# The last feed-forward's normalised input is made chunk by chunk inside the projection before it

### What does this kernel compute?

```python
def _layernorm(x, axis=-1, eps=1e-05):
    m = jnp.mean(x, axis=axis, keepdims=True)
    v = jnp.var(x, axis=axis, keepdims=True)
    return (x - m) / jnp.sqrt(v + eps)
...
    # _L1_attn_ref(x, Wqkv, Wo): 16 heads of 128
    attn = jnp.einsum('bhqk,bkhd->bqhd', probs, xv).reshape(B, S, q_size)
    return attn @ Wo
...
    # _L1_ffn_ref(x, ...)
    logits = xt @ gate_w.T
    scores = jax.nn.softmax(logits.astype(jnp.float32), axis=-1)
    biased = scores + gate_b
    _, idx = jax.lax.top_k(biased, TOPK)
    weights = jnp.take_along_axis(scores, idx, axis=1).astype(x.dtype)
    dw = jnp.zeros((T, E), x.dtype).at[jnp.arange(T)[:, None], idx].add(weights)
    h = jax.nn.silu(jnp.einsum('td,eid->tei', xt, W1)) * jnp.einsum('td,eid->tei', xt, W3)
    y = jnp.einsum('tei,edi,te->td', h, W2, dw)
    z = jax.nn.silu(xt @ Ws1.T) * (xt @ Ws3.T) @ Ws2.T
    return (y + z).reshape(B, S, D)
...
    x = x + _L1_attn_ref(_layernorm(x, axis=-1), L1_attn_Wqkv, L1_attn_Wo)
    x = x + 0.5 * _L1_ffn_ref(_layernorm(x, axis=-1), ...)
    return x
```

### What does the change do?

The projection's block now also makes the input of the last feed-forward. When the four tiles of a chunk have been added to `x`, VectorE makes their scales (ScalarE the roots), VectorE and ScalarE each apply them to two of the four tiles, TensorE transposes them, and ScalarE and VectorE split the result. TensorE does the transposes of chunk c-1 between the second and the third pass of chunk c, and those of the last chunk behind all matmuls. They take two PSUM banks, and the projection's sums go round the other six (`OUTS`). The last `ffn1` leaves `NormedPieces` out and reads the pieces made ahead; the `ffn1` before it is unchanged.

```diff
--- before.py
+++ after.py
@@ -263,6 +263,97 @@
                                    self.xn[:, c * CT + j, h * P:(h + 1) * P], self.k.ident[:, :])
             ins.then_inc(self.turned, 1)
         pe.wait_ge(self.low, 2 + CHUNKS * KD)
+class PiecesAhead:
+    def __init__(self, m, k):
+        self.k = k
+        self.xn = m.sb("ahead_xn", [P, 2, CT, D])
+        self.xT = m.sb("ahead_xT", [P, 2, KD, T], F16)
+        self.mv = m.sb("ahead_mv", [P, TILES, 2])
+        self.std, self.r0, self.vr, self.half = (m.sb("ahead_" + n, [P, TILES]) for n in ("std", "r0", "vr", "half"))
+        self.steps = m.sem("ahead_steps")
+        self.stats = m.sem("ahead_stats")
+        self.var_ready = m.sem("ahead_var")
+        self.rooted = m.sem("ahead_rooted")
+        self.scaled = m.sem("ahead_scaled")
+        self.xn_dve = m.sem("ahead_xn_dve")
+        self.xn_act = m.sem("ahead_xn_act")
+        self.turned = m.sem("ahead_turned")
+        self.high = m.sem("ahead_high")
+        self.low = m.sem("ahead_low")
+    def open(self, dve, banks):
+        self.dve_steps = Steps(dve, self.steps)
+        dve.sem_inc(self.low, banks)
+    def scale(self, dve, c):
+        k, mv, r0, vr, half, s = self.k, self.mv, self.r0, self.vr, self.half, self.dve_steps
+        at = slice(c * CT, (c + 1) * CT)
+        dve.wait_ge(self.stats, c + 1)
+        for t in range(c * CT, (c + 1) * CT):
+            dve.bn_aggr(mv[:, t, :], k.bn[:, t, :]).then_inc(self.var_ready, 1)
+        dve.wait_ge(self.var_ready, (c + 1) * CT)
+        s.link(dve.tensor_scalar(vr[:, at], mv[:, at, 1], EPS, None, ALU.add))
+        dve.wait_ge(self.rooted, c + 1)
+        s.link(dve.reciprocal(r0[:, at], self.std[:, at]))
+        s.link(dve.tensor_tensor(half[:, at], r0[:, at], r0[:, at], ALU.mult))
+        s.link(dve.tensor_tensor(half[:, at], half[:, at], vr[:, at], ALU.mult))
+        s.link(dve.tensor_scalar(half[:, at], half[:, at], -0.5, 1.5, ALU.mult, ALU.add))
+        s.link(dve.tensor_tensor(k.rstd[:, at], r0[:, at], half[:, at], ALU.mult))
+        dve.scalar_tensor_tensor(out=k.shift[:, at], in0=mv[:, at, 0], scalar=-1.0, in1=k.rstd[:, at],
+                                 op0=ALU.mult, op1=ALU.mult).then_inc(self.scaled, 1)
+        dve.wait_ge(self.scaled, c + 1)
+    def apply_dve(self, dve, c):
+        k = self.k
+        if c >= 2:
+            dve.wait_ge(self.turned, (c - 1) * KD)
+        for j in range(CT // 2):
+            t = c * CT + j
+            ins = dve.tensor_scalar(self.xn[:, c % 2, j, :], k.x[:, t, :], k.rstd[:, t:t + 1], k.shift[:, t:t + 1],
+                                    ALU.mult, ALU.add)
+        ins.then_inc(self.xn_dve, 1)
+    def root(self, act, c):
+        at = slice(c * CT, (c + 1) * CT)
+        act.wait_ge(self.var_ready, (c + 1) * CT)
+        act.activation(self.std[:, at], self.mv[:, at, 1], ACT.Sqrt, bias=self.k.eps[:, 0:1]).then_inc(self.rooted, 1)
+    def apply_act(self, act, c):
+        k = self.k
+        act.wait_ge(self.scaled, c + 1)
+        if c >= 2:
+            act.wait_ge(self.turned, (c - 1) * KD)
+        for j in range(CT // 2, CT):
+            t = c * CT + j
+            ins = act.activation(self.xn[:, c % 2, j, :], k.x[:, t, :], ACT.Identity, scale=k.rstd[:, t:t + 1],
+                                 bias=k.shift[:, t:t + 1])
+        ins.then_inc(self.xn_act, 1)
+    def turn(self, pe, c, h, bank):
+        pe.wait_ge(self.xn_dve, c + 1)
+        pe.wait_ge(self.xn_act, c + 1)
+        pe.wait_ge(self.low, c * KD + h + 1)
+        for j in range(CT):
+            ins = pe.transpose(bank[:, j * P:(j + 1) * P], self.xn[:, c % 2, j, h * P:(h + 1) * P],
+                               self.k.ident[:, :])
+        ins.then_inc(self.turned, 1)
+    def make_high(self, act, c, h, bank):
+        act.wait_ge(self.turned, c * KD + h + 1)
+        act.activation(self.xT[:, 0, h, c * CHUNK:(c + 1) * CHUNK], bank, ACT.Copy).then_inc(self.high, 1)
+    def make_low(self, dve, c, h, bank):
+        at = slice(c * CHUNK, (c + 1) * CHUNK)
+        dve.wait_ge(self.high, c * KD + h + 1)
+        dve.tensor_tensor(self.xT[:, 1, h, at], bank, self.xT[:, 0, h, at], ALU.subtract).then_inc(self.low, 1)
 
 
 class Weights:
@@ -1129,7 +1220,7 @@
 LATE = 2
 
 
-def ffn1(nc, k, a, name, w13_pieces, w2_pieces, gw_pieces, prefetch=(), last=False):
+def ffn1(nc, k, a, name, w13_pieces, w2_pieces, gw_pieces, prefetch=(), last=False, made=None):
 
     with ExitStack() as stack:
         m = Core(nc, stack, name)
@@ -1154,7 +1245,8 @@
         lg_ps = m.ps("lg_ps", [P, TILES, E1])
         h_ps = m.ps("h_ps", [P, 2, 2, CHUNK])
         y_ps = m.ps("y_ps", [P, CT, D])
-        nd = NormedPieces(m, k, y_ps[:, :, :].rearrange("p (b t) d -> p b (t d)", b=2))
+        nd = None if made else NormedPieces(m, k, y_ps[:, :, :].rearrange("p (b t) d -> p b (t d)", b=2))
+        xT = made.xT if made else nd.xT
         loaded = m.sem("loaded")
         shared_set = m.sem("shared_set")
         lg_done = m.sem("lg_done")
@@ -1206,7 +1298,8 @@
             dve.sem_inc(y_used, CT)
             dve.memset(dw[:, :, E1:X1], 0.5 / W_SCALE).then_inc(shared_set, 1)
             dve.wait_ge(shared_set, 1)
-            nd.norm(dve)
+            if nd:
+                nd.norm(dve)
             dve.wait_ge(loaded, 16)
 
             def wide(ap):
@@ -1267,7 +1360,8 @@
         @block.scalar
         def _(act):
             act.sem_inc(act_ready, 2)
-            nd.make_pieces(act)
+            if nd:
+                nd.make_pieces(act)
             act.wait_ge(lg_ready, 1)
             act.activation(el[:, :, :], lg[:, :, :], ACT.Exp, scale=1 / W_SCALE).then_inc(el_ready, 1)
 
@@ -1290,12 +1384,13 @@
         @block.tensor
         def _(pe):
             pe.sem_inc(y_done, 2)
-            nd.turn(pe)
+            if nd:
+                nd.turn(pe)
 
 
             for t in range(TILES):
                 for step, (kt, px, pw) in enumerate(product(range(KD), range(2), range(2))):
-                    ins = pe.matmul(lg_ps[:, t, :], nd.xT[:, px, kt, t * P:(t + 1) * P], gw[:, pw, kt, :],
+                    ins = pe.matmul(lg_ps[:, t, :], xT[:, px, kt, t * P:(t + 1) * P], gw[:, pw, kt, :],
                                     start=(step == 0), stop=(step == KD * 4 - 1))
             ins.then_inc(lg_done, 1)
 
@@ -1305,7 +1400,7 @@
                 for n in range(2):
                     for step, (kt, (pw, px)) in enumerate(product(range(KD), PRODUCT)):
                         ins = pe.matmul(h_ps[:, t % 2, n, :], w13[:, pw, kt, e, n, :],
-                                        nd.xT[:, px, kt, c * CHUNK:(c + 1) * CHUNK], start=(step == 0),
+                                        xT[:, px, kt, c * CHUNK:(c + 1) * CHUNK], start=(step == 0),
                                         stop=(step == KD * len(PRODUCT) - 1))
                 ins.then_inc(h_done, 1)
 
@@ -2001,7 +2096,10 @@
                     weigh(H1 - 1, u, bank)
 
 
-def wo1(nc, k, a, wo_pieces, outputs):
+OUTS = 6
+def wo1(nc, k, a, wo_pieces, outputs, ahead):
 
     attT_first, first_in = outputs.first, outputs.first_in
     HB = H1 // 4
@@ -2009,7 +2107,8 @@
         m = Core(nc, stack, "wo1_")
         wo = wo_pieces.pieces[:, :, :].rearrange("p e (h c) -> p e h c", h=H1)
         attT = m.sb("attT", [P, 2, H1, 2, CHUNK], F16)
-        out_ps = m.ps("out_ps", [P, 2, CT, CHUNK])
+        out_ps = m.ps("out_ps", [P, OUTS, CHUNK])
+        turned_ps = m.ps("turned_ps", [P, KD, CHUNK])
         att_in = [[m.sem(f"att_in{b}{n}") for n in range(4)] for b in range(2)]
         done = m.sem("done")
         used = m.sem("used")
@@ -2034,34 +2133,57 @@
 
         @block.vector
         def _(dve):
-            for t in range(TILES):
-                x = k.x[:, t, :]
-                dve.wait_ge(done, t + 1)
-                dve.scalar_tensor_tensor(out=x, in0=out_ps[:, t // CT % 2, t % CT, 0:D], scalar=1 / W_SCALE, in1=x,
-                                         op0=ALU.mult, op1=ALU.add).then_inc(used, 1)
-                dve.wait_ge(used, t + 1)
-                take_stats(dve, k, t)
+            ahead.open(dve, KD)
+            for c in range(CHUNKS):
+                for t in range(c * CT, (c + 1) * CT):
+                    x = k.x[:, t, :]
+                    dve.wait_ge(done, t + 1)
+                    dve.scalar_tensor_tensor(out=x, in0=out_ps[:, t % OUTS, 0:D], scalar=1 / W_SCALE, in1=x,
+                                             op0=ALU.mult, op1=ALU.add).then_inc(used, 1)
+                    dve.wait_ge(used, t + 1)
+                    ins = take_stats(dve, k, t)
+                ins.then_inc(ahead.stats, 1)
+                ahead.scale(dve, c)
+                ahead.apply_dve(dve, c)
+                for h in range(KD):
+                    ahead.make_low(dve, c, h, turned_ps[:, h, :])
+        @block.scalar
+        def _(act):
+            for c in range(CHUNKS):
+                ahead.root(act, c)
+                ahead.apply_act(act, c)
```

(20 more changed lines are left out.)

### What does the profiler show before the change?

How to read it: one execution, slowest core, us unless ns; L and a number is a source line. 1 busy time by engine, 2 the same in 40 slices (tenths; PEclk the granted TensorE clock), 3 DMA queues, 4 the chain that set the end, 5 groups by cost and what they waited for, 6 DMA issues and landing times. The chain is left out here.

```text
span 2151.9 us, 44111 instructions
## 1 busy us (share of the span) xinstructions
PE 1946.0 (90%) x16576; PEld 1194.8 (56%) x16576; DVE 1656.8 (77%) x3616; ACT 1150.5 (53%) x1706; POOL 1022.6 (48%) x919
## 2 busy tenths in 40 slices
PE   4699989998779969995999999999999999988998
PEld 3432223333645544442577777777777777777565
DVE  6589889984665668886999999999999999613565
ACT  3425777786234422332567777777777777700332
POOL 0000120002005416663588888888888888900232
PEclk8669999999869989997999999999999999999899
DMA  1260000000020014455343243234222232261000
GB/s 52 62 127 1 1 1 1 2 2 9 7 98 1 1 20 118 122 151 166 60 124 80 80 119 80 80 80 119 80 80 80 80 80 60 51 251 77 2 20 20
DMA packets 166274, 142.36 MB, mean 66 GB/s; under 512 B 81132, under 2 KB 142460, under 8 KB 160704
## 3 DMA queue, kind: packets, MB, share of 16 engines
q1 hardware_dynamic: 165728, 139.21, 23.3%
q10 hardware_dynamic: 352, 0.53, 0.1%
HBM read 76.09 MB, written 46.56 MB: 57 GB/s over the span
## 5 line engine op out<-in xcount | busy, mean ns | idle before, releaser
L1795 POOL TENSOR_TENSOR attn_low<-attn_prob,attn_high 128x1024 f16<-128x1024 f32 (+2 forms) x448 | 604.1, 1370 | 127.9 <-ACT attn_prob L1909 127.4
L1909 ACT ACTIVATE attn_high<-attn_shift 128x1024 f16<-128x1024 f32 (+2 forms) x448 | 320.3, 715 | 259.1 <-DVE attn_shift L1863 205.9
L1960 PE MATMUL attn_o_ps<-attn_v,attn_high 128*128 128x129 f16 x2176 | 388.0, 219 | 2.1 <-POOL attn_low L1795 2.1
L1961 PE MATMUL attn_o_ps<-attn_v,attn_high 128*128 128x128 f16 x2176 | 388.0, 220 | 0.0
L1962 PE MATMUL attn_o_ps<-attn_v,attn_low 128*128 128x129 f16 x2176 | 386.9, 218 | 0.0
L876 DVE TENSOR_REDUCE attn_part<-attn_ring_ps 128x1 f32<-128x512 f32 (+3 forms) x576 | 341.4, 654 | 46.6 <-PE attn_ring_ps L955 23.6
L942 ACT ACTIVATE attn_prob<-attn_score_ps 128x1024 f32<-128x1024 f32 (+3 forms) x320 | 268.8, 901 | 107.9 <-PE attn_score_ps L1003 106.9
L1863 DVE TENSOR_TENSOR attn_shift<-attn_score_ps,attn_row 128x1024 f32<-128x1024 f32 (+3 forms) x384 | 308.8, 818 | 18.0 <-PE attn_score_ps L1940 17.3
L1909 ACT ACTIVATE attn_prob<-attn_shift 128x1024 f32<-128x1024 f32 (+2 forms) x448 | 315.8, 705 | 0.0
L1823 DVE TENSOR_REDUCE attn_part<-attn_max_ps 128x1 f32<-128x512 f32 x384 | 262.1, 685 | 44.1 <-PE attn_max_ps L1924 40.6
L1197 POOL TENSOR_TENSOR f_hid_pieces<-f_hid,f_hid_pieces 128x512 f16<-128x512 f32 x72 | 83.0, 1155 | 383.1 <-ACT f_hid_pieces L1278 382.6
(11 more groups left out here) (215 smaller groups left out, 3122.2 us busy)
## 6 DMA issues: line engine op xcount, KB each, us to landing
qk_scr<-qkv_qk SPq DMA_DIRECT2D x80, 256.0 KB
attT_scr<-attT SPq DMA_DIRECT2D x64, 256.0 KB, 2.4
attn_row<-row_scr SPq DMA_DIRECT2D x62, 256.0 KB, 3.4
attn_q<-qk_scr SPq DMA_DIRECT2D x15, 1024.0 KB, 5.1
wo_attT<-attT_scr SPq DMA_DIRECT2D x15, 1024.0 KB, 9.8
v_scr<-qkv_v SPq DMA_DIRECT2D x16, 258.0 KB, 3.4
attn_v<-v_scr SPq DMA_DIRECT2D x4, 1032.0 KB, 7.5
row_scr<-attn_mxT SPq DMA_DIRECT2D x248, 0.5 KB
```

The source lines that it names most:

```text
L1795: ins = pool.tensor_tensor(low[:, u % plan.RING, s, off:CHUNK], prob[:, u % 2, s, off:CHUNK], high[:, u % plan.RING, s, off:CHUNK], ALU.su ...
L1909: ins = act.activation(out, shift[:, u % 2, s, off:CHUNK], ACT.Exp, scale=SCALE)
L1960: pe.matmul(o_ps[:, t, 0:VO], ph, vh, start=start, stop=False, skip_group_check=True)
L1961: pe.matmul(o_ps[:, t, 0:D1], ph, vl, start=False, stop=False, skip_group_check=True)
```

### What were the times without the change?

| what | value |
|---|---|
| time, median of 3 runs | 2153.83 us (2153.35 to 2155.46) |
| time of the profiled execution | 2153.59 us |
| its span in the trace | 2151.9 us |
| TensorE (PE) busy | 1946.0 us, 90% |
| VectorE (DVE) busy | 1656.8 us, 77% |
| ScalarE (ACT) busy | 1150.5 us, 53% |
| GpSimd (POOL) busy | 1022.6 us, 48% |
| mean granted TensorE clock | 0.94 of full speed |

### Did it help?

New time over old: 0.9962, so close to no change.

The changed kernel takes 2146.34 us (median of 10 runs, 2143.53 to 2151.74), the kernel before 2155.29 us beside it (median of 10, 2152.19 to 2157.19). The medians lie 9.0 us apart; the ratio of the runs is 0.9962, 95% interval 0.9952 to 0.9973, which is 8.2 us less (5.8 to 10.3). The profiled executions took 2146.58 us with a span of 2144.9 us, and 2153.59 us with one of 2151.9 us: 7.0 us less.

What follows compares the result with a forecast made beforehand. The prediction took TensorE to set the projection's pace, with serial work behind it. 9.8 us less there, 3.3 us more for moved transposes and 0.7 us less on logits made 7.2 us less: 2146.6 us, range 2144.0 to 2149.3.

Steps and rivals of the forecast that it cites:

- The serial stretch: From the projection's last sum to the logits: about 8 us in place of 17.8, 9.8 us less.
- The application: Behind the last sum, scales applied to two tiles on each engine: about 0.8 us.
- The scales: Behind the last sum, with twelve aggregations fewer: 2.2 us in place of 3.1.
- transposes and splitting: Last eight transposes and splitting ahead of the logits: 3.4 us at the low clock, perhaps 2.6 at the high one.
- The transposes in the projection: Three chunks' transposes moved into the busy projection: 1.1 us each with the switch, 3.3 us more.
- 20.4 us for a chunk's 192 matmuls: In the projection, TensorE's time per chunk, from 94 matmuls in 10 us at clock 1.00.
- The logits: Behind the last transposes, logits may run faster than 3.59 us: up to 1.8 us gain, 0.7 on average.
- The sum: Whole kernel: net 6.5 us less, with 0.7 from the logits 7.2 us less in all.
- The way to a slower kernel: In the projection, TensorE waits some 4 us at three turns: 2159 us; chance of a slower kernel 0.03.

### Why the prediction came out right, and which terms missed

The kernel became faster because the preparation of three of the four chunks left the serial stretch between the projection's last sum and the gate's logits. That stretch fell from 17.81 to 7.64 us in the traces, 10.17 us, against 2.6 us that the transposes cost inside the projection and 0.54 us lost behind the first logit: 7.0 us less. With the transposes and splittings put back behind the projection, and only the normalising done ahead, the ratio to the kernel before was 0.999 (0.9975 to 1.0004) in place of 0.9962. With the transposes left in the projection but one half chunk earlier, where their input isn't ready, TensorE waited 4.17 us three times and the kernel took 2165.03 us. The six PSUM banks alone moved nothing: chunks 20.96 us apart and 17.81 us to the logits, as before.

- **The serial stretch, forecast at about 8 us in place of 17.8.** It was 7.64 us: addition and statistics 0.9 us, scales 2.0, application up to the first transpose 1.2, transposes and splitting 2.6, block change 0.9. The application was forecast at 0.8 us from VectorE's rows alone; ScalarE's two tiles took 1.09 us where VectorE's took 0.74, and the transposes wait for both. The scales were 0.2 us cheaper than forecast, and transposes and splitting came to the 2.6 us that were written for them. The forecast's own terms add up to 7.3 to 7.5 us; about 8 was taken, with no term for the difference, so the forecast gain of 9.8 us was 0.4 us too small.
- **The transposes in the projection, forecast at 3.3 us.** They cost 0.87 us a chunk (21.83 against 20.96 us), 2.6 us in all. The size was 0.7 us too large: it took half of the 1.95 us that eight took at the low clock and added a switch that doesn't show. The 1.95 us run to the end of the last of the eight; from the start of the first to the start of the next matmul it is 1.73 us at 0.50 (in the run with the transposes half a chunk earlier) and 0.87 us at 1.00. Half was right, then, and the number that was halved was not the one that a stream of matmuls pays. That they would wait for nothing, since they come 10 us behind the chunk's end, was right: the trace has no wait of TensorE at those three turns. The forecast's 20.4 us for a chunk's 192 matmuls is a misreading on the side, on which no term rests: the 94 of the 10 us also count matmuls that reach over its ends, and the chunks are 20.96 us apart.
- **The logits, forecast to be 0.7 us shorter on average, up to 1.8.** This step was wrong, in its premise as well. The last transposes did start ahead of the clock's fall (eight in 1.06 us, from 4.1 us behind the last sum), but the fall came about 5 us behind the last sum all the same, and the logits ran at 0.50. The premise was that the clock would halve their time. With idle matmuls put where TensorE would have waited, the clock stayed at 1.00 and the 128 logit matmuls took 3.34 us; in the kernel before, at 0.50, they took 3.59. From the first logit to the first product that is 25.0 ns a matmul (3.20 us) at 1.00 and 26.8 ns (3.43 us) at 0.50. The Trainium skill, "TensorE: Matmul & The Clock Gate", section "Wait — 56ns, not 53.3ns?", says that matmuls start no closer than about 25 ns however few columns they have; an estimate from that figure is 3.2 us or more for 128 of them, and the trace agrees with its 25.0 ns. In place of a gain, the way from the first logit to VectorE's first instruction behind the choice of the experts grew by 0.54 us, of which a gap of 0.38 us between the logits' matmuls is most.
- **The sum.** The forecast of 7.2 us less (6.5 and 0.7) and the 7.0 us of the traces lie close because the misses cancel: 0.4 us more from the stretch and 0.7 us less for the transposes against 1.2 us on the logits. That is luck, and so in part is the time of 2146.34 us beside the forecast 2146.6: the forecast started from 2153.83 us for the kernel before, which took 2155.29 us when both were run together. The measured ratio gives 5.8 to 10.3 us less, which holds the 7.0 of the traces; whether the runs gained more than these isn't resolved.
- **The way to a slower kernel, waits of 4 us at each turn.** It didn't come about, but its mechanism is real and dearer than the 12 us written for it: with the transposes half a chunk earlier the kernel lost 18.7 us against the change, 12.5 us of it in the three waits and most of the rest in work at the low clock behind them.

### What carries over to other kernels?

A serial stretch between two stages that are bound by TensorE can be put inside the first one chunk by chunk. What it then cost here was the work on TensorE alone, 2.6 us for 10.2 us, because each piece stands far enough behind its input: the transposes stand 10.3 us behind a chunk's last sum, and their input is ready 4.1 us behind it. Read the distance of chunks on the engine that consumes the sums; in these two traces it repeats to 0.01 us, where the kernel's time scatters by some us. Before crediting a faster clock to a stretch, see whether its instructions are held by the clock at all.

### What did the runs show of the hardware that was not expected?

- Matmuls of 8 columns hardly follow the clock: 25.0 ns apart at 1.00, 26.8 ns at 0.50. Eight float32 transposes of 128x128 do: from the first one's start to that of the next matmul 1.73 us at 0.50 and 0.87 us at 1.00.
- With the clock held at 1.00 up to there, a wait of TensorE of 2.16 us, behind 5.3 us of products in the run with idle matmuls, was followed by a fall to 0.50 that the changed kernel doesn't have at that place; the group of 12 products behind it took 4.45 us in place of 2.76. Idle matmuls only moved the low stretch to where its price is higher.
- The logits show a gap of 0.38 us, in which TensorE waits for nothing that the profile shows, with the change and with the transposes put behind the projection; it isn't there before, nor in the run with idle matmuls or the one with earlier transposes. Its cause stays open.
